# Routing and expert stage of a decoder kernel: overlapped rounds, regions per expert, rows scattered straight to the output

## The chip, the cores and the metric

The kernel runs on one core of one Trainium2 chip. The metric is the device time of one execution in microseconds. The engines are TensorE (PE: matmuls and transposes, PEld: its weight loads), VectorE (DVE), ScalarE (ACT), GpSimd (POOL) and SyncE (SP, which issues most of the DMAs). Each works through its own queue of instructions in order, and they meet at semaphores.

## The reference, cut to what matters

A decoder of two layers over x of 16 x 256 tokens by 256 features (4096 tokens, 32 tiles of 128 rows): a Mamba block, cross-attention, a quantized feed-forward block, self-attention, a second cross-attention, and last a transformer block with a mixture of 8 experts. All in float32. The change is in that last part:

```python
y = _layer_norm(x + _mha(x, Wqkv, bqkv, Wo, bo), g1, be1)
# _moe(y): every token goes to the one expert with the highest logit
logits = xf @ Wg.T                      # 4096 x 8
idx = jnp.argmax(logits, axis=-1)
for e in range(E):
    m = (idx == e)[:, None].astype(xf.dtype)
    h = jax.nn.relu(xf @ W1[e] + b1[e])     # 256 -> 1024
    out = out + m * (h @ W2[e] + b2[e])     # 1024 -> 256
z = _layer_norm(y + out, g2, be2)
x = x + z
```

## The kernel before, in words

`program` (line 3006) runs the stages one behind the other, each a `Stage` with its own buffers and semaphores and a block in which each engine has its program. `P` is 128, `D` 256, `NT` 32 tiles, `SLOTS` = 39. The second cross-attention leaves its result twice: in DRAM (`scratch`) and, read back in another order of tokens, in `dealt` in SBUF. `attention(..., "batch")` reads `dealt` and writes x + attention to `X`.

**`route`** (line 2579) sorts the tokens by expert. It takes 8 rounds of four tiles. In each, DVE copies the tiles to `yi` (line 2688), takes the statistics (`layer_norm_stats`, lines 98 to 108) and an inverse root by twelve small dependent operations (`inverse_root`, line 111), normalizes (line 2692), scales and shifts (lines 2694, 2696) and copies back to X (line 2698). PE transposes (line 2666), ACT copies the transposes out of PSUM (line 2657), PE makes the logits, 16 passes of 8 columns (line 2671), and DVE copies them out (line 2701), and waits for that before the next round. Behind the eight rounds DVE picks each token's expert, PE counts with two matmuls against a triangle and against ones (lines 2678, 2679), and DVE works out the position of every token: the rank within its expert plus the start of that expert's tiles, which needs the totals of all experts. Only then does POOL scatter the 32 tiles to `ysort` in DRAM (line 2648), 128 rows each, with one index a row. SP has filled `ysort` with zeros before that (line 2624), since each expert's rows are rounded up to whole tiles; 4096 rows and 8 experts need at most 39 slots of 128.

**`moe`** (line 2742) works through the 39 slots. SP fetches the slot's rows (`fetch`, line 2789) and, with the expert's number read into a register (line 2792), its `w1`, 1 MB (line 2793); two buffers of each. The `w2` of all experts, 8 MB, is fetched once, behind the first two slots' fetches (line 2800). PE goes: up projection of slot j (line 2952, 32 passes), transposes of slot j+1 (line 2939), down projection of slot j-1 (line 2964, 16 passes). It waits for all of `w2` ahead of slot 1. ACT applies bias and ReLU (line 2878), DVE copies the bias of the slot (line 2898) and does the layer norm of the result (`finish`, lines 2910 to 2914) in a single buffer `z`. POOL adds rows and second bias for a later slot (`start`, line 2833) and weighs the result (`weigh`, lines 2839 and 2845); DVE starts the next `finish` only when POOL has read `z`. SP stores each slot to `zsort` (line 2812). Behind the last slot POOL gathers 32 tiles from `zsort` by the positions (line 2861) and DVE adds them to `dealt` (line 2927).

**`store`** (line 2985) writes `dealt` to the output with 16 DMAs of SP (line 2995).

Between stages all engines meet at a barrier (`clear_semaphores`, line 63).

```python
with pe.Fori(0, ITER) as i:
    pe.wait_ge(yb_ready, i + 1)
    ...
    pe.wait_ge(yT_ready, (i + 1) * DC)
...
def body(j, k, n):
    up(j, k, n)
    turn_y(j + 1, (k + 1) % 2, n + k)
    down(j - 1, (k + 1) % 2)
```

Of the kernel before, what the change touches and what calls it, by code (L numbers as in the profile page):

```python
# [23 lines left out]
P = 128  # L24
D = 256
# [2553 lines left out]
def route(nc, A, ident, Y, ysort, pos, expert):  # L2579

    LT, E = 4, 8
    ITER = NT // LT
    ROUND = 12582912.0
    with Stage(nc, "route") as st:
        sb, ps, sem = st.sb, st.ps, st.sem
        wg = sb("wg", [P, DC, E])
        g1, be1 = sb("g1", [P, D]), sb("be1", [P, D])
        stats, mv, pad = sb("stats", [P, LT, 6]), sb("mv", [P, LT, 2]), sb("pad", [P, 1])  # L2590
        veps, guess, tmp, rstd = (sb(n, [P, LT]) for n in ("veps", "guess", "tmp", "rstd"))
        yi = sb("yi", [P, LT, D])
        yb, yT = sb("yb", [P, LT, D]), sb("yT", [P, DC, LT * P])
        logits = sb("logits", [P, NT, E])
        best = sb("best", [P, NT])
        chosen, rank = sb("chosen", [P, NT, E]), sb("rank", [P, NT, E])
        zeros = sb("zeros", [P, SLOTS // 3, D])
        before, ones = sb("before", [P, P]), sb("ones", [P, P])
        descend = sb("descend", [P, E])
        keep = sb("keep", [P, E, NT])  # L2600
        slot = sb("slot", [P, SLOTS])
        count, upto = sb("count", [P, E, NT]), sb("upto", [P, E, NT])
        tiles, end, base = sb("tiles", [P, E]), sb("end", [P, E]), sb("base", [P, E])
        ended = sb("ended", [P, SLOTS, E - 1])
        posf, expertf = sb("posf", [P, NT]), sb("expertf", [P, SLOTS])
        ps_t = [ps(f"t{k}", [P, LT * P]) for k in range(DC)]
        ps_l = ps("l", [P, LT, E])
        ps_rank, ps_count = ps("rank", [P, NT, E]), ps("count", [P, NT, E])

        loaded, zeroed, cleared, const_ready = sem("loaded"), sem("zeroed"), sem("cleared"), sem("const_ready")  # L2610
        yb_ready, turned, yT_ready = sem("yb_ready"), sem("turned"), sem("yT_ready")
        nstep, y_done = sem("norm_step"), sem("y_done")
        logits_ps, logits_ready = sem("logits_ps"), sem("logits_ready")
        step, chosen_ready, counted, pos_ready, scattered = (
            sem("dve_step"), sem("chosen_ready"), sem("counted"), sem("pos_ready"), sem("scattered"))
        block = st.block()

        @block.sync
        def _(sp):
            for dst, name in ((wg, "moe_wg"), (g1, "ba_g1"), (be1, "ba_be1")):  # L2620
                sp.dma_start(whole(dst), A[name]).then_inc(loaded, 16)
            sp.wait_ge(zeroed, 1)
# [3 lines left out]
            sp.wait_ge(loaded, 48)  # L2626
            sp.wait_ge(cleared, 48)

        @block.gpsimd
        def _(pool):  # L2630
            nc.gpsimd.memset(zeros[:, :, :], 0.0).then_inc(zeroed, 1)
            nc.gpsimd.memset(before[:, :], 1.0).then_inc(zeroed, 1)
            nc.gpsimd.memset(ones[:, :], 1.0).then_inc(zeroed, 1)
            nc.gpsimd.memset(keep[:, :, :], 1.0).then_inc(zeroed, 1)
            pool.wait_ge(zeroed, 4)
# [3 lines left out]
            nc.gpsimd.affine_select(out=keep[:, :, :], in_=keep[:, :, :], compare_op=ALU.is_ge, fill=0.0,  # L2639
                                    base=-1, pattern=[[0, E], [1, NT]], channel_multiplier=0).then_inc(const_ready, 1)  # L2640
            nc.gpsimd.iota(slot[:, :], [[1, SLOTS]], base=0, channel_multiplier=0,
                           allow_small_or_imprecise_dtypes=True).then_inc(const_ready, 1)
            nc.gpsimd.iota(descend[:, :], [[-1, E]], base=E, channel_multiplier=0,
                           allow_small_or_imprecise_dtypes=True).then_inc(const_ready, 1)
            pool.wait_ge(cleared, 48)
            pool.wait_ge(pos_ready, 1)
            for t in range(NT):
                nc.gpsimd.indirect_dma_start(
                    ysort, bass.IndirectOffsetOnAxis(ap=pos[:, t:t + 1], axis=0), Y[:, t, :], None).then_inc(scattered, 16)
            pool.wait_ge(scattered, 16 * NT)  # L2650

        @block.scalar
        def _(act):
            with act.Fori(0, ITER) as i:
                for c in range(DC):
                    act.wait_ge(turned, i * DC + c + 1)
                    nc.scalar.activation(yT[:, c, :], ps_t[c][:, :], ACT.Identity).then_inc(yT_ready, 1)

        @block.tensor
        def _(pe):  # L2660
            pe.wait_ge(loaded, 48)
            with pe.Fori(0, ITER) as i:
                pe.wait_ge(yb_ready, i + 1)
                for c in range(DC):
                    for t in range(LT):
                        mm = nc.tensor.transpose(ps_t[c][:, t * P:(t + 1) * P], yb[:, t, c * P:(c + 1) * P], ident[:, :])
                    mm.then_inc(turned, 1)
                pe.wait_ge(yT_ready, (i + 1) * DC)
                for t in range(LT):
                    for c in range(DC):  # L2670
                        mm = nc.tensor.matmul(ps_l[:, t, :], yT[:, c, t * P:(t + 1) * P], wg[:, c, :],
                                              start=(c == 0), stop=(c == DC - 1))
                mm.then_inc(logits_ps, 1)
            pe.wait_ge(chosen_ready, 1)
            pe.wait_ge(const_ready, 4)
            flat = lambda v: v[:, :, :].rearrange("p t e -> p (t e)")

            nc.tensor.matmul(flat(ps_rank), before[:, :], flat(chosen), start=True, stop=True).then_inc(counted, 1)
            nc.tensor.matmul(flat(ps_count), ones[:, :], flat(chosen), start=True, stop=True).then_inc(counted, 1)

        @block.vector
        def _(dve):
            dve.wait_ge(loaded, 48)
            ch = Chain(dve, nstep, per=1 + 3 * LT + ROOT_STEPS + 1)
            over = lambda v: v[:, :].rearrange("p (a d) -> p a d", a=1).broadcast_to([P, LT, D])
            with dve.Fori(0, ITER) as i:
                ch.start(i)
                ch.link(nc.vector.tensor_scalar(yi[:, :, :], Y[:, bass.ds(i * LT, LT), :], 1.0, None, ALU.mult))
                layer_norm_stats(nc, ch, yi, LT, stats, mv, pad)
# [450 lines left out]
```

## Time and profile before

| | us |
|---|---|
| median of 3 runs | 3882.99 |
| lowest, highest | 3862.26, 3892.85 |
| the profiled execution's own time | 3889.88 |
| its span (first to last instruction) | 3888.2 |
| PE busy in the span | 3032.6 (78%) |
| DVE busy | 2404.8 (62%) |
| ACT busy | 1623.6 (42%) |
| POOL busy | 1029.7 (26%) |
| mean granted clock of PE | 0.856 |

The profile is of one execution. Its times are microseconds from the start of the span. Busy shares are means over six very different stages; what is at stake here is the last 594 us. The granted clock is a share of PE's full speed, 2.4 GHz: it stands at 0.50 or 1.00 at any moment. "x4" in a row means four instructions told together, and what stands in brackets is the idle time before it and the engine that ended it.

### The profile page before, as it was taken

Reading aid. Unit: us, or ns where it says so; the run is one execution under the profiler, and the core shown is the slowest. Engines: PE = TensorE matmul, PEld = TensorE weight load, DVE = VectorE, ACT = ScalarE, POOL = GpSimd, SP = SyncE. Lnnn points to the kernel's source line nnn. Section 1 sums busy time; section 2 is a strip of 40 time slices with the busy share of each in tenths; the row PEclk is TensorE's granted clock in tenths of the full one; section 3 lists DMA queues with packets and bytes.
Section 4 is the critical chain, followed back from the end, with each engine's and each line's share of the span. In section 5 each row is a group of like instructions: output and inputs, shape, how many; then the busy total and the mean of one; then the engine's idle time right before and its main releaser. Section 6 shows DMA issues by size and latency. Waiting matters only on the chain. (4 is left out here: it accounts for less than half of the span.)

```text
span 3888.2 us, 61141 instructions
## 1 busy us (share of the span) xinstructions
PE 3032.6 (78%) x21548; PEld 2167.7 (56%) x21549; DVE 2404.8 (62%) x5743; ACT 1623.6 (42%) x3042; POOL 1029.7 (26%) x624
## 2 busy tenths in 40 slices
PE   3888888888689975775899999988995777328990
PEld 2666656566557752443555555545663665318990
DVE  4898898989834448995566666623443565513542
ACT  2666666666423333551354555433442232002330
POOL 1887887777700000000000000000000000032233
PEclk9888889888879997886799999967987999559995
DMA  3212121121120010001011111101122001025543
GB/s 112 88 44 87 43 87 60 70 87 44 44 71 16 14 45 3 1 1 38 12 20 24 19 19 18 19 5 60 39 44 55 17 17 34 30 114 201 180 170 91
DMA packets 79961, 208.40 MB, mean 54 GB/s; under 512 B 13343, under 2 KB 58655, under 8 KB 69767
## 3 DMA queue, kind: packets, MB, share of 16 engines
q1 hardware_dynamic: 76679, 197.18, 16.2%
q0 software_dynamic: 3072, 8.39, 0.7%
q8 instruction: 135, 2.21, 0.2%
q14 instruction: 75, 0.61, 0.0%
HBM read 152.51 MB, written 23.33 MB: 45 GB/s over the span
## 5 line engine op out<-in xcount | busy, mean ns | idle before, releaser
L354 POOL TENSOR_TENSOR mamba_u<-mamba_dtx,mamba_bc 128x1024 f32<-128x1024 f32 x256 | 598.4, 2360 | 127.8 <-PE mamba_ps_y L606 127.7
L439 ACT ACTIVATE mamba_ps_decay<-mamba_dt,mamba_a 128x256 f32<-128x256 f32 x1024 | 427.0, 464 | 182.8 <-DVE mamba_hc L516 130.8
L507 DVE TENSOR_TENSOR_SCAN mamba_ps_decay<-mamba_ps_decay,mamba_u 128x1024 f32<-128x1024 f32 x192 | 439.3, 2288 | 0.0
L1919 ACT ACTIVATE self_prob<-self_ps_t 128x1024 f32<-128x1024 f32 x256 | 255.5, 1023 | 215.7 <-DVE self_ps_t L2023 171.7
L2141 PE MATMUL self_ps_s<-self_qk 16*128 16x256 f32 x1968 | 302.9, 428 | 54.4 <-DVE self_top L2012 47.8
L2167 PE MATMUL self_ps_t<-self_qk 20*128 20x256 f32 x2048 | 314.1, 431 | 1.9 <-ACT self_prob L1919 1.9
L2012 DVE CUSTOM_DVE_ANT_0 self_sums<-self_ps_s,self_bias 128x256 f32<-128x256 f32 x492 | 179.3, 421 | 170.9 <-PE self_ps_s L2141 143.0
L1464 DVE TENSOR_REDUCE cross_top<-cross_ps_s 128x8 f32<-128x960 f32 x128 | 148.2, 1157 | 193.8 <-PE cross_ps_s L1582 193.8
L2141 PEld LDWEIGHTS self_ps_s<-self_qk 16*128 16x128 f32 x1968 | 181.0, 198 | 152.0 <-DVE self_top L2012 93.9
L606 PE MATMUL mamba_ps_y<-ident,mamba_hc 128*128 128x128 f32 x1536 | 201.9, 283 | 78.7 <-DVE mamba_hc L516 78.7
L516 DVE TENSOR_TENSOR mamba_hc<-mamba_ps_decay,mamba_bc 128x1024 f32<-128x1024 f32 x192 | 235.0, 1224 | 9.9 <-DVE mamba_ps_decay L507 2.6
L1857 POOL TENSOR_TENSOR self_ao<-self_part 128x512 f32<-128x512 f32 x16 | 20.4, 1276 | 811.8 <-DVE self_part L2040 811.8
L606 PEld LDWEIGHTS mamba_ps_y<-ident,mamba_hc 128*128 128x128 f32 x1536 | 177.3, 145 | 92.9 <-DVE mamba_hc L516 90.8
L1374 ACT ACTIVATE cross_prob<-cross_ps_t 120x2048 f32<-120x2048 f32 x64 | 120.2, 1877 | 232.1 <-PE cross_ps_t L1617 232.1
L2005 DVE TENSOR_REDUCE self_top<-self_ps_s 128x4 f32<-128x1024 f32 x123 | 150.4, 1223 | 88.1 <-PE self_ps_s L2141 88.1
L2167 PEld LDWEIGHTS self_ps_t<-self_qk 20*128 20x128 f32 x2048 | 187.8, 200 | 12.2 <-ACT self_prob L1919 5.9
L1323 POOL TENSOR_TENSOR X<-X,cross_bo 128x512 f32<-128x512 f32 x32 | 40.3, 1269 | 524.3 <-ACT cross_xn L1353 413.9
L1582 PE MATMUL cross_ps_s<-cross_kT,cross_q 16*128 16x120 f32 x2048 | 166.0, 306 | 10.2 <-DVE cross_top L1464 5.3
L1582 PEld LDWEIGHTS cross_ps_s<-cross_kT,cross_q 16*128 16x128 f32 x2048 | 143.2, 209 | 44.6 <-issue 22.5
L2952 PE MATMUL experts_ps_h<-experts_yT,experts_w 128*128 128x128 f32 x1248 | 150.8, 281 | 18.2 <-DMA experts_w<-in_moe_w_dram 18.2
L507 DVE TENSOR_TENSOR_SCAN mamba_u<-mamba_ps_decay,mamba_u 128x1024 f32<-128x1024 f32 x64 | 146.3, 2286 | 29.8 <-POOL mamba_u L354 20.5
L2952 PEld LDWEIGHTS experts_ps_h<-experts_yT,experts_w 128*128 128x128 f32 x1248 | 150.3, 197 | 20.7 <-DMA experts_w<-in_moe_w_dram 18.8
(416 smaller groups left out, 6403.0 us busy)
## 6 DMA issues: line engine op xcount, KB each, us to landing
mamba_bc<-mamba_rows SPq DMA_DIRECT2D x32, 2048.0 KB, 9.3
experts_w<-in_moe_w_dram SPq DMA_DIRECT2D x39, 1024.0 KB, 4.6
self_qk<-self_stage SPq DMA_DIRECT2D x128, 96.0 KB, 3.8
cross_q<-cross_q SPq DMA_DIRECT2D x32, 224.0 KB, 3.0
ysort<-route_zeros SPq DMA_DIRECT2D x3, 1664.0 KB, 11.0
X<-ysort SPq DMA_DIRECT2D x39, 128.0 KB, 2.0
zsort<-X SPq DMA_DIRECT2D x39, 128.0 KB, 1.7
X<-in_x_dram SPq DMA_DIRECT2D x1, 4096.0 KB, 14.1
```

The costliest lines, as they stand in the source:

```text
L354: nc.gpsimd.tensor_tensor(u[:, g % NU, :, :], dtx[k][:, m:m + 1, :].broadcast_to([P, Q, N]), bc[k][:, Q * q:Q * (q + 1), :], ALU.mult).the ...
L439: ins = nc.scalar.activation(decay_of(g)[:, s, :], dt[k][:, m, :], ACT.Exp, scale=a[:, m, Q * q + s:Q * q + s + 1])
L507: nc.vector.tensor_tensor_scan(flat(h_of(g)), flat(decay_of(g)[:, :, :]), flat(u[:, g % NU, :, :]), 0.0, ALU.mult, ALU.add).then_inc(h_rea ...
L516: nc.vector.tensor_tensor(hc_of(g), h_of(g), bc[k][:, NS + Q * q:NS + Q * (q + 1), :], ALU.mult).then_inc(hc_dve, 1)
L606: mm = nc.tensor.matmul(ps_y[:, r, :], hc_of(g)[:, j, r * P:(r + 1) * P], ident[:, :], start=False, stop=(q == QG - 1 and j == Q - 1), is_ ...
L1582: mm = nc.tensor.matmul(ps_s[:, jj, e * NK:(e + 1) * NK], q[a][i % QB][rows, c, t * P:(t + 1) * P], kT[a][rows, c, i * NK:(i + 1) * NK], s ...
L1919: nc.scalar.activation(prob[n % RING][:, 2 - 2 * e:4 - 2 * e, :, :].rearrange("p j a n -> p j (a n)"), ps_t[1 - e][:, :, :], ACT.Exp).then ...
L2005: nc.vector.tensor_reduce(top[i % 2][:, :, e:e + 2].rearrange("p t j -> p j t"), banks[:, :, :].rearrange("p j (t k) -> p j t k", t=LT), AX.X,
L2012: ins = nc.vector.tensor_tensor_reduce(out=sums[:, n % 2, jj * LT + t, :], in0=banks[:, jj, t * S:(t + 1) * S], in1=bias[:, t, :], scale=1 ...
L2141: mm = nc.tensor.matmul(banks[:, jj, t * S:(t + 1) * S], qk[a][i % RING][at:at + K_SCORE, 0, c, t * P:(t + 1) * P], qk[a][i % RING][at:at ...
L2167: mm = nc.tensor.matmul(ps_t[1 - e][:, j % 2, a * S:(a + 1) * S], qk[a][i % RING][at:at + K_FULL, 1 + s, c, kc * P:(kc + 1) * P], qk[a][i ...
L2952: mm = nc.tensor.matmul(ps_h[k][:, f * P:(f + 1) * P], w1[p][:, c, at:at + P], yT[:, c * P:(c + 1) * P], start=(c == 0), stop=(c == DC - 1))
```

## The change

- **`route`** takes the statistics of all 32 tiles at once, ahead of the rounds; ACT normalizes with them. It has 8 rounds of four tiles that overlap (two buffers). Each expert owns a region of 4096 + 128 rows in `rows` in DRAM, so a token's place is known when its own round is counted: the rank within the expert (matmuls against the triangle, against ones for earlier rounds, in `cum`, and for earlier tiles of the round) plus the region's start. POOL scatters each round's four tiles at once.
- A row has 257 elements: the 256 of y and the number of its token. For that the attention writes to `YI`, with rows of 257.
- Nothing is filled with zeros; SP writes 128 rows of padding behind each region's last row (token numbers that point at 128 spare rows of `scratch` and of the output), and one tile of padding for unused slots. A slot is found by `row_at`.
- `w2` is fetched by SP at the start of `route`.
- **`moe`**: POOL takes the token numbers out of the fetched rows, gathers the residuals x from `scratch` by them, adds residual, weighed result and bias, and scatters the rows of each slot to the output. The stores to `zsort`, the final gathers, `dealt`'s adds and `store` are gone. SP's and POOL's programs are written out for all slots.
- The output tensor has 128 spare rows, cut off by the host.

The diff, cut to its core (`after` is a wait that is left out where its value is not above zero):

```diff
-def route(nc, A, ident, Y, ysort, pos, expert):
+REGION = NT * P + P
+def route(nc, A, ident, YI, scratch, rows, expert, row_at, w2, w2_loaded):
...
         def _(sp):
+            for dst, name in loads:
                 sp.dma_start(whole(dst), A[name]).then_inc(loaded, 16)
-            for k in range(3):
-                sp.dma_start(ysort.rearrange("(s p) d -> p s d", p=P)[:, k * (SLOTS // 3):(k + 1) * (SLOTS // 3), :],
-                             zeros[:, :, :]).then_inc(cleared, 16)
+            sp.dma_start(whole(w2), A["moe_w2"]).then_inc(w2_loaded, 16)
...
+            sp.dma_start(rows[E * REGION:E * REGION + P, :], padding[:, :]).then_inc(padded, 16)
+            sp.dma_start(scratch[B * S:B * S + P, :], padding[:, 0:D]).then_inc(padded, 16)
+            sp.wait_ge(at_ready, 1)
+            for e in range(E):
+                at = sp.value_load(pad_at[0:1, e:e + 1], min_val=0, max_val=E * REGION - P)
+                sp.dma_start(rows[bass.ds(at, P), :], padding[:, :]).then_inc(padded, 16)
+            sp.wait_ge(padded, 16 * (E + 2))
...
         def _(pool):
-            pool.wait_ge(pos_ready, 1)
+            pool.wait_ge(id_ready, 1)
             for t in range(NT):
+                if t % LT == 0:
+                    pool.wait_ge(y_ready, t // LT + 1)
+                    pool.wait_ge(pos_ready, t // LT + 1)
                 nc.gpsimd.indirect_dma_start(
-                    ysort, bass.IndirectOffsetOnAxis(ap=pos[:, t:t + 1], axis=0), Y[:, t, :], None).then_inc(scattered, 16)
+                    rows, bass.IndirectOffsetOnAxis(ap=pos[:, t:t + 1], axis=0), YI[:, t, :], None).then_inc(scattered, 16)
...
         def _(act):
+            def normalized(c):
+                act.wait_ge(coef_ready, 1)
+                after(act, y_ready, c - 1)
+                for t in range(LT):
+                    n = c * LT + t
+                    ins = nc.scalar.activation(yn[c % 2][:, t, :], Y[:, n, :], ACT.Identity, bias=shift[:, n:n + 1],
+                                               scale=r1[:, n:n + 1])
+                ins.then_inc(normed, 1)
+            normalized(0)
+            normalized(1)
+            for c in range(CH):
+                for d in range(DC):
+                    act.wait_ge(turned, c * DC + d + 1)
...
+                    nc.scalar.activation(yT[c % 2][:, d, :], ps_t[c % 2][d][:, :], ACT.Identity).then_inc(yT_ready, 1)
+                if c + 2 < CH:
+                    normalized(c + 2)
...
         def _(dve):
+            layer_norm_stats(nc, ch, Y, NT, stats, mv, pad)
+            inverse_root(nc, link, mv, NT, veps, guess, tmp, r1)
...
+            affine(0)
+            for c in range(CH):
+                if c + 1 < CH:
+                    affine(c + 1)
+                if c:
+                    place(c - 1)
+                choose(c)
+            place(CH - 1)
+            dve.wait_ge(totalled, 1)
...
+            nc.vector.tensor_copy(row_at[:, :], rowf[:, :]).then_inc(at_ready, 1)
...
         def _(pe):
+            for c in range(CH):
+                pe.wait_ge(y_ready, c + 1)
...
+                for d in range(DC):
                     for t in range(LT):
...
+                if c:
+                    rank_of(c - 1)
+                pe.wait_ge(yT_ready, (c + 1) * DC)
...
+            rank_of(CH - 1)
...
-def moe(nc, A, X, ident, ysort, zsort, pos, expert, spare):
+def moe(nc, A, out, ident, scratch, rows, expert, row_at, spare, w2, w2_loaded):
...
+            def fetch(j, k):
+                at = sp.value_load(row_at[0:1, j:j + 1], min_val=0, max_val=E * REGION)
+                sp.dma_start(got[k][:, :], rows[bass.ds(at, P), :]).then_inc(y_loaded[k], 16)
...
-            sp.dma_start(whole(w2), A["moe_w2"]).then_inc(w2_loaded, 16)
...
             def refetch(j, k):
                 sp.wait_ge(y_turned, j + 1)
                 sp.wait_ge(base_ready, j + 1)
+                sp.wait_ge(token_ready, j + 1)
...
+            def start(j):
+                k, q = j % 2, j % RING
+                e = pool.value_load(expert[0:1, j:j + 1], min_val=0, max_val=E - 1)
+                pool.wait_ge(y_loaded[k], (j // 2 + 1) * 16)
+                after(pool, stored[q], j // RING * 16)
+                nc.gpsimd.tensor_copy(token[q][:, :], got[k][:, D:W]).then_inc(token_ready, 1)
                 nc.gpsimd.tensor_tensor(base[:, k, :].rearrange("p (a d) -> p a d", a=1),
-                                        y[:, k, :].rearrange("p (a d) -> p a d", a=1),
+                                        got[k][:, 0:D].rearrange("p (a d) -> p a d", a=1),
                                         b2[:, bass.ds(e, 1), :], ALU.add).then_inc(base_ready, 1)
+                pool.wait_ge(token_ready, j + 1)
+                nc.gpsimd.indirect_dma_start(xs[:, q, :], None, scratch,
+                                             bass.IndirectOffsetOnAxis(ap=token[q][:, 0:1], axis=0)).then_inc(gathered[q], 16)
+            def weigh(j):
+                q = j % RING
+                pool.wait_ge(gathered[q], (j // RING + 1) * 16)
+                nc.gpsimd.tensor_tensor(rest, xs[:, q, :], be2[:, :], ALU.add).then_inc(rest_ready, 1)
                 pool.wait_ge(normed, j + 1)
                 nc.gpsimd.tensor_tensor(z[:, :], z[:, :], g2[:, :], ALU.mult).then_inc(scaled, 1)
                 pool.wait_ge(scaled, j + 1)
-                nc.gpsimd.tensor_tensor(zout[:, k, :], z[:, :], be2[:, :], ALU.add).then_inc(zout_ready, 1)
+                pool.wait_ge(rest_ready, j + 1)
+                nc.gpsimd.tensor_tensor(zout[:, q, :], z[:, :], rest, ALU.add).then_inc(zout_ready, 1)
+                pool.wait_ge(zout_ready, j + 1)
+                if j:
+                    pool.wait_ge(stored[(j - 1) % RING], ((j - 1) // RING + 1) * 16)
+                nc.gpsimd.indirect_dma_start(out, bass.IndirectOffsetOnAxis(ap=token[q][:, 0:1], axis=0), zout[:, q, :],
+                                             None).then_inc(stored[q], 16)
+            start(0)
+            for j in range(SLOTS):
+                if j + 1 < SLOTS:
+                    start(j + 1)
+                weigh(j)
...
-            for t in range(NT):
-                dve.wait_ge(gathered[t % GB], 16 * (t // GB + 1))
-                nc.vector.tensor_tensor(X[:, t, :], X[:, t, :], gather[t % GB][:, :], ALU.add).then_inc(x_done, 1)
-def store(nc, X, out, dealt):
```

## Rows read from the trace of the kernel before

**Rows 1.** Busy time by stage: us, busy us of each engine (x instructions), clock, DMA share, GB/s.
```profile
3294.20:3436.20 142.00, 46.47 (x196) 41.60 (x196) 81.00 (x262) 9.57 (x16) 4.67 (x8) 0.50 0.12 38
...
3514.00:3805.00 291.00, 281.84 (x1914) 265.04 (x1914) 138.92 (x700) 96.83 (x341) 83.53 (x115) 0.98 0.47 166
```

**Rows 2.** The timeline of one routing round: start us, busy us, engine, line, operation.
```profile
3314.66 1.41 DVE L102 BATCH_NORM_STATS2 route_stats<-route_yi 128x6 f32<-128x256 f32 x4
...
3318.90 1.38 DVE L2692 TENSOR_SCALAR route_yi<-route_yi,route_mv,route_rstd 128x256 f32<-128x256 f32 x4
...
3322.85 1.97 PE L2666 MATMUL route_ps_t<-ident,route_yb 128*128 128x128 f32 x8 [9.78 <-DVE route_yb L2696]
...
3324.00 0.60 ACT L2657 ACTIVATE route_yT<-route_ps_t 128x512 f32<-128x512 f32 x1 [14.56 <-PE route_ps_t L2666]
...
3325.51 3.58 PE L2671 MATMUL route_ps_l<-route_wg,route_yT 128*128 128x8 f32 x16 [0.69 <-ACT route_yT L2657]
...
3329.93 0.69 DVE L2688 TENSOR_SCALAR route_yi<-X 128x1024 f32 x1 [0.43 <-DVE route_logits L2701]
```

**Rows 3.** The timeline at the edges of the routing and of its scatters.
```profile
3294.66 2.87 POOL L2631 MEMSET route_zeros<- 128x3328 f32 x1 [54.49 <-POOLq L46]
...
3436.28 1.17 POOL L2648 DMA_INDIRECT ysort<-X,pos  x1 [136.88 <-DVE pos L2733]
...
3475.71 0.96 POOL L2648 DMA_INDIRECT ysort<-X,pos  x1 [0.30 <-issue]
...
3482.26 0.84 SPq L2788 DMA_DIRECT2D experts_b<-in_moe_b_dram  x2
```

**Rows 4.** The timeline of TensorE: slot 1, and a later slot.
```profile
3513.97 6.63 PE L2952 MATMUL experts_ps_h<-experts_yT,experts_w 128*128 128x128 f32 x32 [16.35 <-DMA experts_w<-in_moe_w_dram]
...
3567.59 3.73 PE L2952 MATMUL experts_ps_h<-experts_yT,experts_w 128*128 128x128 f32 x32
```

**Rows 5.** DMA issues of the last stages: out<-in, engine, count, KB, median us to landing.
```profile
experts_w<-in_moe_w_dram SPq DMA_DIRECT2D x1, 25.7
...
ysort<-X,pos POOLq DMA_INDIRECT x32, 2.4
...
X<-zsort,pos POOLq DMA_INDIRECT x32, 2.7
```

**Rows 6.** The timeline of POOL in two successive slots.
```profile
3564.48 0.73 POOL L2839 TENSOR_TENSOR experts_z<-experts_z,experts_g 128x256 f32<-128x256 f32 x1 [4.77 <-DVE experts_z L2914]
...
3571.73 0.73 POOL L2839 TENSOR_TENSOR experts_z<-experts_z,experts_g 128x256 f32<-128x256 f32 x1 [4.63 <-DVE experts_z L2914]
```

**Rows 7.** The timeline behind the last matmul, and the store.
```profile
3797.76 0.42 DVE L2910 TENSOR_TENSOR experts_z<-experts_ps_z,X 128x256 f32<-128x256 f32 x1 [1.74 <-POOL X L2845]
...
3802.51 0.72 POOL L2845 TENSOR_TENSOR X<-experts_z,experts_be 128x256 f32<-128x256 f32 x1
...
3848.39 33.24 SPq L2995 DMA_DIRECT2D out_dram<-dealt  x16
```

**Rows 8.** The timeline of SyncE's fetches at the start of the experts.
```profile
3486.21 0.43 SPq L2789 DMA_DIRECT2D X<-ysort  x1
...
3487.45 0.35 SPq L2793 DMA_DIRECT2D experts_w<-in_moe_w_dram  x1
```

**Rows 9.** Busy time and clock of two other stretches, columns as in rows 1.
```profile
3496.00:3500.00 4.00, 1.63 (x15) 1.39 (x13) 0.00 (x0) 2.34 (x9) 0.00 (x0) 1.00 0.68 295
...
2535.00:2565.00 30.00, 28.18 (x174) 14.71 (x170) 7.08 (x30) 10.31 (x13) 0.00 (x0) 0.50 0.01 2
```

**Rows 10.** The timeline of VectorE beside POOL's operations and without.
```profile
3528.26 0.73 POOL L2839 TENSOR_TENSOR experts_z<-experts_z,experts_g 128x256 f32<-128x256 f32 x1 [35.56 <-DVE experts_z L2914]
...
3528.51 0.50 DVE L2898 TENSOR_SCALAR experts_b_slot<-experts_b 128x8 f32 x1 [0.34 <-issue]
...
3565.23 0.17 DVE L2898 TENSOR_SCALAR experts_b_slot<-experts_b 128x8 f32 x1 [0.82 <-issue]
...
3808.03 0.43 DVE L2927 TENSOR_TENSOR dealt<-dealt,X 128x256 f32<-128x256 f32 x1 [6.41 <-DMA X<-zsort,pos]
```

More of the change, by code:

```diff
@@ L2576, in _ @@
                 second_layer(i)
-def route(nc, A, ident, Y, ysort, pos, expert):
-    LT, E = 4, 8
-    ITER = NT // LT
+REGION = NT * P + P
+def route(nc, A, ident, YI, scratch, rows, expert, row_at, w2, w2_loaded):
+    E, LT, CH = 8, 4, NT // 4
+    W = D + 1
     ROUND = 12582912.0
+    DUMMY = float(E * REGION)
     with Stage(nc, "route") as st:
         sb, ps, sem = st.sb, st.ps, st.sem
[L2588 to L2597, printed above, removed]
-        before, ones = sb("before", [P, P]), sb("ones", [P, P])
[L2599 to L2615, printed above, removed]
@@ new lines, in route @@
+        Y = YI[:, :, 0:D]
+        wg, g1, be1, ids = sb("wg", [P, DC, E]), sb("g1", [P, D]), sb("be1", [P, D]), sb("ids", [P, NT + 1])
+        stats, mv, pad = sb("stats", [P, NT, 6]), sb("mv", [P, NT, 2]), sb("pad", [P, 1])
+        veps, guess, tmp, r1, shift = (sb(n, [P, NT]) for n in ("veps", "guess", "tmp", "r1", "shift"))
+        yn = [sb(f"yn{k}", [P, LT, D]) for k in range(2)]
+        yT = [sb(f"yT{k}", [P, DC, LT * P]) for k in range(2)]
+        best, picked, rank = sb("best", [P, 2, LT]), sb("picked", [P, LT, E]), sb("rank", [P, LT, E])
@@ new lines, in route @@
+        chosen = [sb(f"chosen{k}", [P, LT, E]) for k in range(2)]
+        some, cum = sb("some", [P, E]), [sb(f"cum{k}", [P, LT, E]) for k in range(2)]
+        before, ones = sb("before", [P, P]), sb("ones", [P, P])
+        descend, region = sb("descend", [P, E]), sb("region", [P, E + 1])
+        posf, pos = sb("posf", [P, LT]), sb("pos", [P, NT], I32)
+        padding = sb("padding", [P, W])
+        slot, which = sb("slot", [P, SLOTS]), sb("which", [P, E + 1])
+        total, tiles, end = sb("total", [P, E]), sb("tiles", [P, E]), sb("end", [P, E + 1])
@@ L2641, in _ @@
[L2641 to L2645, printed above, removed]
-            pool.wait_ge(pos_ready, 1)
+            for dst, pattern, base in ((slot, [[1, SLOTS]], 0), (descend, [[-1, E]], E),
+                                       (region, [[REGION, E + 1]], 0), (which, [[1, E + 1]], 0)):
+                nc.gpsimd.iota(dst[:, :], pattern, base=base, channel_multiplier=0,
+                               allow_small_or_imprecise_dtypes=True).then_inc(const_ready, 1)
@@ L2659, in _, with rank_of @@
         @block.tensor
         def _(pe):
[L2661 to L2664, printed above, removed]
+            flat = lambda v: v.rearrange("p t e -> p (t e)")
+            def rank_of(c):
+                pe.wait_ge(chosen_ready, c + 1)
+                pe.wait_ge(const_ready, 7)
+                if c:
+                    pe.wait_ge(cum_ready, c)
+                    after(pe, pos_ready, c - 1)
+                out = ps_r[c % 2]
+                nc.tensor.matmul(flat(out[:, :, :]), before[:, :], flat(chosen[c % 2][:, :, :]), start=True, stop=False,
+                                 skip_group_check=True)
+                nc.tensor.matmul(flat(out[:, :, :]), ones[:, :], flat(cum[c % 2][:, :, :]), start=False, stop=False,
+                                 skip_group_check=True)
+                for n in range(1, LT):
+                    mm = nc.tensor.matmul(flat(out[:, n:LT, :]), ones[:, :], flat(chosen[c % 2][:, 0:LT - n, :]), start=False,
+                                          stop=(n == LT - 1), skip_group_check=True)
+                mm.then_inc(ranked, 1)
@@ L3038, in program @@
                 self_attention(nc, A, X, ident)
-        store(nc, X, out, "moe" in stages)
 def layout(inputs):
```

272 lines of the change are left out of this document (121 added, 151 removed).

## The prediction

> **What bounds the kernel now.** I read the busy time by stage first: 142.0 us of routing with TensorE (PE) busy 33%, and 291.0 us of experts with PE busy 97% (281.84) [rows 1]. The change touches only what follows the last attention stage, 594 us of the span of 3888.2: these two and the stretches between and behind them, whose edges the next rows give: 46 us in which GpSimd (POOL) alone issues the 32 scatters, 32 us of start of the experts, 43 us in which POOL issues the 32 gathers of the results, and 39.8 us of store in which no engine computes.
>
> Then the order of time in one round of four tiles of the routing [rows 2]: the VectorE (DVE) chain, transposes at 3322.85, logits from 3325.51, the next round at 3329.93. One engine runs at a time, 16.0 us a round, 8 rounds. After them DVE places all tokens, POOL scatters from 3436.28, 32 in 40.4 us, and SyncE (SP) begins the experts at 3482.26 [rows 3]. The waits of PE show what starts the experts: up to 3513.97 it stands 16.35 us for the w2 weights, which take 25.7 us to land [rows 4, 5]. After that a slot of 128 rows is 7.25 us of PE with no wait; the same step of POOL comes 7.25 us later each time, 3564.48 and 3571.73 [rows 6]. At the end the last slot's chain leads to the gathers, then to the 16 stores [rows 7].
>
> **The routing.** Removed: DVE's copy in and out, 0.69 us each, the logits copy, and DVE's four normalizations, 1.38 us a round [rows 2], which go to ScalarE (ACT). The filling of the sorted array with zeros goes as well; it lay beside the first round and gives nothing. POOL's first operation is at 3294.66 [rows 3]; there I let the new routing begin, since its statistics no longer wait for the loads. Then:
> - Statistics of all 32 tiles: 32 x 0.35 = 11.3 us (four take 1.41). Aggregation and root take 2.83 for four tiles (3316.07 to 3318.90); 28 more aggregations at my value of 0.09 (bounds 0.05 to 0.2) 2.6, one product 0.2. DVE is done 16.9 us in [rows 2].
> - ACT normalizes four tiles. No such row; a 128x512 copy takes 0.60, so 0.38 is my value for 128x256 with its own coefficients, 1.5 us (1.2 to 2.4 for four). DVE's scale and shift take 2.55 (3320.28 to 3322.85). So the first tiles are ready after 21 us, and the first logits 6.4 us later, which is what a round takes from its transposes to its logits [rows 2]: 27.4 us.
> - The seven further rounds overlap. PE has 1.97 us of transposes, five rank matmuls of two passes (0.22 a pass, as the 16 of the logits take 3.58: 2.1 us) and 3.58 of logits: 7.7 us, with the hand-over 7.85. ACT's copies (0.60 each) lie beside the rank matmuls. DVE has 2.5 of scale and shift, 1.7 for the choice and 0.8 for the placing (eight and four small operations of about 0.2): 5.0, hidden. POOL has four scatters, 4 x 1.27 = 5.1 [rows 3], hidden. 7 x 7.85 = 55 us.
> - Behind the last logits: choice 1.1, rank 2.4, placing 0.9. The last indices stand at 27.4 + 55 + 4.4 = 86.8 us.
> - Then two branches. POOL: four scatters and 2.4 to land [rows 3, 5], 7.5 us. DVE and SP: 20 more DVE operations, 15 of 0.2 and five over 351 columns that I take at 0.45 (256 columns take 0.42 [rows 7]), 5.3 us; then SP writes the padding behind each of 8 regions, each at an index read into a register. A weight fetch with such an index goes out 1.24 us after the fetch ahead of it [rows 8]: 8 x 1.2 = 9.6 (0.7 to 1.6 each), and 2.4 to land. This branch is longer, 17.3 us, and the scatters are hidden under it.
> - From the last scatter's landing (3475.71 + 0.96 + 2.4) to the first SP instruction of the experts the old kernel took 3.2 us [rows 3, 5]. New routing: 86.8 + 17.3 + 3.2 = 107.3 us, against 3482.26 - 3294.66 = 187.6. **Saved: 80.3 us.**
>
> PE's clock decides the rounds. It was granted 0.50 (1.2 GHz) through the old routing [rows 1]. Against a rise in the new one: 30 us of the self-attention stage stood at 0.50 while PE worked 28.18 of them. For it: 4 us at the expert start had 1.00 (2.4 GHz) right behind the first run of matmuls [rows 9]. I stay at the level of the same stage. At 1.00 PE's round would be some 3.9 us, DVE and the hand-overs would set 5.3, and 18 us more would be saved.
>
> **The start of the experts.** w2 is now requested at the start of the routing; its 25.7 us lie beside the statistics and the first rounds. PE's wait ahead of slot 1, 16.35 us, goes. Slot 1 then ran 6.63 us where a warm slot takes 3.73 [rows 4], since PE had stood: 2.9 more. Against that, a fetch ahead of the first weights carries an index now, 0.7 us. **Saved: 18.6 us.**
>
> **The slots.** PE's work is the same, 7.25 us. SP drops the store and reads one more index, some 3 us in 7.25. POOL gets most. It had three adds or products of 0.73 a slot [rows 6]. New on it: the token's cast (128x1, my value 0.15, bounds 0.06 to 0.7), a gather and a scatter at 1.27 each, one more add, and the wait for the product ahead of the scatter, 0.15. In POOL's order the scatter has behind it the next slot's index read (0.36, bounds 0 to 0.8 by SP's), cast, base add, gather, and the add of the residual. Sum: 2 x 1.27 + 4 x 0.85 (each with its gap, 0.73 to 0.9) + 0.15 + 0.15 + 0.36 = 6.6 us in 7.25. Bounds: 6.0, or 8.1 with both indirect DMAs at 2.0. POOL's new waits are for landings: the gather is issued a slot ahead (2.7 us to land) and the scatter waited for is the slot's before (2.4) [rows 5]; both are done inside 7.25 us. DVE waits for POOL's product because z has one buffer: this loop of DVE and POOL takes 5.6 us where PE doesn't bound it, from the add at 3797.76 to the product's end at 3803.23 and the hand-over [rows 7]. Both 6.6 and 5.6 lie under 7.25, so **slots cost nothing more**; with that cover gone each 0.1 us costs 3.8 us over 38 slots.
>
> **The end.** 32 gathers, 32 adds and 16 stores go. After the last product, 3803.23, the old chain took until 3888.2 [rows 7]. Now: 0.2 hand-over, 1.0 of issue, 2.4 to land, 0.3 to finish: 3807. **Saved: 81 us** (79 to 83, the landing between 1 and 5). The output's rows are the same 4 MB, written beside the slots, where DMA is busy 47% [rows 1].
>
> **Free.** The attention writes into rows of 257 elements: the same element counts on POOL and DVE, bounds 0 to +1 us. DMAs of 1028 bytes a row instead of 1024: 0 to +0.5 us a landing, hidden but for the padding. The larger output and the host's cut cost no device time.
>
> **Sum.** 80.3 + 18.6 + 81 = 180 us. Made against the profiled execution: span 3888.2, its time 3889.9; it would take 3710. That execution is 6.9 us above the median of the runs, 3883.0; in terms of the median the forecast is 3883 - 180 = **3703 us**, a ratio of 0.954.
>
> **A rule that speaks against it.** DVE's small copy of the bias, line 2898, takes 0.17 us alone and 0.50 beside POOL: it started at 3528.51 and ended at 3529.01, as POOL's product from 3528.26 had ended (3528.99) [rows 10]. So a POOL operation can hold a DVE one until it is done. The Trainium skill ("SBUF — State Buffer", section "Who interferes with whom") says that a VectorE operation with two SBUF inputs, or in a two-port mode, and a GpSimd operation that reads SBUF exclude each other, the second to start waiting for the whole of the first; this row agrees. By it the nine small two-input operations of each layer norm could be held, each by up to one add of POOL. By the rows alone: the new POOL work stands beside DVE's chain, where the old stood behind it. But DVE's add of two SBUF tiles at 3808.03 takes 0.43 us while a gather is being issued [rows 10], so the indirect DMAs don't hold it. That makes rival A.
>
> **The rivals.**
> - A, a slot is bound by DVE and POOL together. The loop of 5.6 us stretches by what POOL has beside DVE's chain: two adds of 0.73 give 7.1 and stay hidden; with the gather (0.96), 5.6 + 2.4 = 8.0 a slot, 0.77 x 38 = 29 us lost: 3732. Indirect DMAs at 2.0 us give about the same. For it: the 0.50. Against: 0.43 beside a gather. It decides from a stretch of 1.65 us, or POOL work of 7.25.
> - B, PE's clock rises in the rounds: 3685, as above.
> - C, slower than before: the scatter to the output. POOL issues slot j's only when slot j-1's has landed, and the next slot's work stands behind that wait. If rows landed late under the weights' 1 MB a slot, a slot would be landing plus 1 us of issue. From 6.2 us of landing it costs; from 10.9 (a slot of 11.9, 4.7 x 38 = 180) it eats all; 13 us would give 3960. For it: w2's 25.7 us, a big transfer. Against: 2.4 and 2.7 us for this size [rows 5], and the old slots stored beside the same weights without a wait of PE.
> - D, the routing doesn't overlap as written: a round waits for the placing or for ACT and takes, say, 12 us: 7 x 4.2 = 29 us lost, 3732. The order in the code speaks against it: ACT is two groups ahead and everything has two buffers.
>
> **How the numbers follow.** Forecast 0.48, B 0.22, A 0.17, D 0.08, C 0.03, 0.02 for other mishaps. The range: low end B with 10 us off for the padding at half my price, 3675; high end A's 29 us nearly doubled, 3755. A difference of 1% (39 us: 3844 and 3922) is about what a measurement of this kernel can tell from no change. Only C, or A and D together and doubled, reach 3844: faster 0.95, same 0.02, slower 0.03.
>
> **What the changed profile would show.** Routing right: clock 0.50, rounds of 7.9 us, scatters in fours between them, SP's eight padding writes last. Start right: no wait of PE over 6 us after the first weights. Slots right: up projections every 7.25 us, POOL issuing some 6.6 us of each. End right: one scatter, then nothing, 4 us behind the last product. Wrong would be: a slot of 8 us with small DVE operations of 0.3 to 0.9 (A), POOL waiting for the scatter's landing (C), rounds of 5.3 us with clock 1.00 (B), PE waiting for ACT or the placing (D).

## The result, and the profile after

The changed kernel takes 3711.4 us (median of 4 runs, 3707.1 to 3722.8) against 3873.8 (4 runs), a ratio of 0.958, 95% interval 0.953 to 0.963. The forecast was 3703, 0.954. The profiled execution took 3712.65 us, its span is 3710.9.

Busy time by stage, the kernel after (columns as in [rows 1]): statistics; first round; seven rounds; what follows them; start of the experts; slots 1 to 38; the end.
```profile
3273.20:3289.10 15.90, 0.00 (x0) 0.00 (x0) 15.35 (x81) 0.01 (x1) 1.34 (x9) 0.53 0.98 389
3289.10:3300.10 11.00, 5.51 (x25) 5.14 (x26) 4.92 (x6) 7.18 (x14) 0.00 (x0) 0.50 0.61 252
3300.10:3350.20 50.10, 50.03 (x239) 49.94 (x238) 28.90 (x90) 18.18 (x34) 26.59 (x26) 0.50 0.19 66
3350.20:3374.70 24.50, 2.73 (x12) 2.63 (x12) 7.40 (x31) 0.00 (x0) 6.53 (x7) 0.50 0.23 83
3374.70:3390.90 16.20, 6.11 (x37) 5.51 (x37) 0.92 (x2) 1.95 (x8) 4.48 (x7) 0.63 0.68 256
3390.90:3701.20 310.30, 289.50 (x1914) 262.55 (x1914) 141.89 (x700) 97.71 (x345) 193.16 (x265) 0.99 0.49 172
3701.20:3710.90 9.70, 0.00 (x0) 0.00 (x0) 0.00 (x0) 0.00 (x0) 1.03 (x1) 0.50 0.04 14
```
The third line answers to the first of [rows 1]: PE, busy 33% before, is busy 50.03 of 50.10 us at the same clock of 0.50. The sixth answers to the second of [rows 1]: PE had 97% of its time, now 93%.

The timeline of two rounds, kernel after (against [rows 2]):
```profile
3321.40 1.95 PE L2792 MATMUL route_ps_t<-ident,YI 128*128 128x128 f32 x8
...
3323.14 0.47 PE L2777 MATMUL route_ps_r<-route_chosen,route_before 128*128 128x32 f32 x2
...
3323.88 2.07 ACT L2667 ACTIVATE route_yn<-YI,route_shift,route_r 128x256 f32<-128x256 f32 x4
...
3325.13 3.56 PE L2801 MATMUL route_ps_l<-route_wg,route_yT 128*128 128x8 f32 x16
...
3327.20 0.97 POOL L2654 DMA_INDIRECT rows<-YI,route_pos  x1 [1.95 <-DVE route_pos L2729]
...
3328.55 1.95 PE L2792 MATMUL route_ps_t<-ident,YI 128*128 128x128 f32 x8
```
A round is 7.15 us (3321.40 to 3328.55), PE has no wait in it, and ACT, DVE and the scatters lie beside it.

The timeline of two slots of the experts, kernel after (against [rows 6]):
```profile
3497.27 0.73 POOL L2906 TENSOR_TENSOR experts_z<-experts_z,experts_g 128x256 f32<-128x256 f32 x1 [2.22 <-DVE experts_z L2973]
...
3498.07 0.73 POOL L2909 TENSOR_TENSOR X<-experts_z,X 128x256 f32<-128x256 f32 x1
...
3499.08 1.03 POOL L2913 DMA_INDIRECT out_dram<-X,experts_token  x1 [0.28 <-POOL X L2909]
3500.11 0.21 POOL L2892 CAST experts_token<-experts_got 128x1 int32<-128x1 f32 x1
3500.25 0.73 POOL L2893 TENSOR_TENSOR X<-experts_got,experts_b 128x256 f32<-128x256 f32 x1
...
3501.04 0.42 DVE L2969 TENSOR_TENSOR experts_z<-experts_ps_z,X 128x256 f32<-128x256 f32 x1 [3.02 <-PE experts_ps_z L3019]
...
3501.78 0.34 SPq L2858 DMA_DIRECT2D experts_got<-rows  x1
...
3504.45 0.44 PE L2994 MATMUL experts_ps_y<-ident,experts_got 128*128 128x128 f32 x2
3504.52 0.41 DVE L2973 TENSOR_SCALAR experts_z<-experts_z,experts_mv,experts_rstd 128x256 f32<-128x256 f32 x1
...
3505.62 3.71 PE L3019 MATMUL experts_ps_z<-w,X 128*128 x16 [0.73 <-issue]
...
3505.81 0.72 POOL L2909 TENSOR_TENSOR X<-experts_z,X 128x256 f32<-128x256 f32 x1
...
3509.37 0.42 DVE L2969 TENSOR_TENSOR experts_z<-experts_ps_z,X 128x256 f32<-128x256 f32 x1 [3.44 <-PE experts_ps_z L3019]
```
Here a slot is no longer 7.25 us: from the up projection of slot 2 (3398.22) to that of slot 38 (3682.25) a slot is 7.89. The rows show a loop over two slots. Slot j's product (3498.07) has the scatter, the cast and the base add of slot j+2 behind it in POOL's order. Only when that add is done may SP fetch the rows of slot j+4 into the same buffer (3501.78); they have landed 2.6 us later (2.3 in the median), PE transposes them (3504.45), and only then comes the down projection that stands behind the transposes in PE's order (3505.62), whose result DVE normalizes for POOL's next product. Once around: 11.30 us from the product to DVE's add at 3509.37, 3.48 from such an add to the norm (3501.04 to 3504.52), 1.29 to the product (3505.81): 16.1 us for two slots, 15.8 by the mean. The kernel before, the same steps:
```profile
3565.29 0.73 POOL L2845 TENSOR_TENSOR X<-experts_z,experts_be 128x256 f32<-128x256 f32 x1
...
3566.38 0.72 POOL L2833 TENSOR_TENSOR X<-X,experts_b 128x256 f32<-128x256 f32 x1 [0.36 <-issue]
...
3567.35 0.34 SPq L2789 DMA_DIRECT2D X<-ysort  x1
```
There the fetch went out 2.06 us after the product had started, now 3.71.

The late rows do not show as a wait of the transposes. PE's waits in 280 us of slots, and its register read for the down projection in the slot above, kernel after:
```profile
PE experts_ps_z L3019 <- issue: 12.0, 26, 0.7
PE experts_ps_y L2994 <- DMA experts_got<-rows: 0.2, 1, 0.2
```
```profile
L3013 PEldq TENSOR_LOAD <-expert x1: 306/306/306, 3504.5 to 3504.5; - x1
```
In this slot the last piece of the rows landed at 3504.40, just as the up projection ended, so the transposes started on time. But `down` reads its expert's number into a register (line 3013), and in PE's order this read stands behind the wait for the rows. It starts at 3504.54, and the down projection follows 1.1 us after it. In the old kernel the read was done while the up projection ran. From the transposes to the down projection PE now takes 0.80 us in the mean of 36 slots, where it took 0.22: 0.58 of the 0.64 us that a slot has grown.

**Where the time went.** From the first routing work to the end, 593.5 us became 437.7:

| stretch | before | after | saved | forecast |
|---|---|---|---|---|
| routing, to SP's first instruction of the experts | 187.6 | 101.6 | 86.0 | 80.3 |
| from there to the up projection of slot 2 | 41.9 | 23.5 | 18.4 | 18.6 |
| 36 slots | 260.8 | 284.0 | -23.2 | 0 |
| from the up projection of slot 38 to the end | 103.3 | 28.7 | 74.6 | 81 |
| sum | 593.6 | 437.8 | 155.8 | 180 |

The two spans differ by 177.3. The other 21.5 us lie ahead of the changed code: its first work starts at 3294.7 in one profile and 3273.2 in the other. In the twelve profiles of the kernels of this study with the change, all with the same instructions up to there, it starts between 3258.6 and 3300.7; the old kernel's 3294.7 lies in that range, so these 21.5 us cannot be counted as a gain of the change. So the experiments below are compared from the first statistics of the routing to the end ("the part": 437.7 us here) and by the mean of 36 slots, not by their whole time.

### The profile page after: what moved, and what is told of

Read it like the earlier page. It is cut to its first block and busy times, and to the rows that moved or that the text cites. A ratio compares the mean times of both kernels' runs of the same rounds, so it can differ in the third digit from the quotient of the medians.

```text
span 3710.9 us, 61059 instructions
## 1 busy us (share of the span) xinstructions
PE 3025.8 (82%) x21618; PEld 2167.4 (58%) x21627; DVE 2370.0 (64%) x5654; ACT 1639.4 (44%) x3074; POOL 1112.2 (30%) x748
## 3 DMA queue, kind: packets, MB, share of 16 engines
q1 hardware_dynamic: 63383, 184.11, 15.8%
## 5 line engine op out<-in xcount | busy, mean ns | idle before, releaser
L2167 PE MATMUL self_ps_t<-self_qk 20*128 20x256 f32 x2048 | 304.0, 419 | 1.8 <-ACT self_prob L1919 1.8
L344 POOL TENSOR_TENSOR mamba_u<-mamba_u,mamba_bc 128x1024 f32<-128x1024 f32 x64 | 150.6, 2353 | 35.5 <-DVE mamba_u L507 35.4
L3019 PE MATMUL experts_ps_z<-w,X 128*128 x624 | 144.5, 385 | 13.2 <-issue 12.0
```

The source lines that it names most:

```text
L344: nc.gpsimd.tensor_tensor(hc_of(g), h_of(g), bc[k][:, NS + Q * q:NS + Q * (q + 1), :], ALU.mult).then_inc(hc_pool, 1)
L2167: mm = nc.tensor.matmul(ps_t[1 - e][:, j % 2, a * S:(a + 1) * S], qk[a][i % RING][at:at + K_FULL, 1 + s, c, kc * P:(kc + 1) * P], qk[a][i ...
```

## The experiments

Theory Y: the loop above sets the slot. Theory A, the forecast's rival: POOL and DVE hold each other's operations, or POOL has too much work. In the changed kernel a slot takes 7.89 us and the part 437.7; PE alone needs 7.25. Where no timed ratio is given, an experiment was executed once, under the profiler.

**e_order.** POOL's order; moves the scatter only.
```
-start(j+1): cast, base add, gather(j+1);  weigh(j): rest, z*g2, product, scatter(j)
+gather(j+1); rest, z*g2, product(j); cast, base add(j+2); scatter(j)
```


> POOL's order in the experts: the cast and the base add of slot j+2 stand ahead of the scatter of slot j, the gather of j+1 behind it. Theory Y (a slot is bound by a loop through memory: DVE's norm, POOL's product, scatter 1.03, cast, base add, SP's next fetch of rows, 2.4 us of landing, PE's transposes, down projection, DVE again; 15.8 us for two slots): 1.3 us leave a loop of 15.8 us that needs 14.5 for PE alone, so a slot falls from 7.89 us to 7.25 to 7.3, some 23 us off, about 3688. Theory A (POOL's and DVE's operations hold each other, or POOL has too much work): the same work in another order, a slot stays at 7.8 to 7.9, 3711 within 5 us.

A slot takes 7.51 us, the part 426.2. Timed, the ratio to the kernel before is 0.958 (0.953 to 0.963), no lower than the change's own; the stretch ahead of the change varies by more than the 11.5 us gained. The slot lies between what Y and A expected. Of 0.64 us, 0.38 went with the scatter's place; the other 0.26 are taken up in e_rest.

**e_three.**
```
-got = [.. for k in range(2)];   fetch(j + 2, j % 2)
+got = [.. for k in range(3)];   fetch(j + 3, j % 3)
```


> Three buffers for the fetched rows, the fetch one slot further ahead; every operation and POOL's order unchanged. Theory Y: the fetch leaves the loop altogether, a slot at 7.25 us, some 24 us off, about 3687; PE's waits for the rows go to nothing. Theory A: a slot stays at 7.8 to 7.9 us, 3711 within 5.

A slot takes 7.69 us, the part 432.2, timed 0.961 (0.957 to 0.966). Neither theory expected that. PE's waits in this kernel, 210 us of slots:
```profile
PE experts_ps_h L3009 <- DMA experts_w<-in_moe_w_dram: 7.0, 14, 1.1
```
The rows are early, and from the transposes to the down projection PE takes 0.22 us again; now the weights come late. SP issues them behind the row fetch, which still waits for the base add.

**e_norest.** Leaves out the addition of be2.
```
-rest = xs + be2;  zout = z + rest
+zout = z + xs
```


> Leaves out one addition: the offset be2 of the last layer norm is not added, so POOL has one add of 0.74 us less in each slot. A memset of POOL behind its last waits marks the time at which they end. Theory Y: that add lies in POOL's idle time ahead of DVE's norm, so a slot stays at 7.85 to 7.9 us. Theory A: POOL has 0.8 us less in a slot and stands beside DVE's chain less, a slot at 7.25 to 7.5 us, 15 to 24 us off. The mark tells of the end: at about 3703.7 if the last scatter's landing is seen at once and the rest of the 9.7 us is behind the program, at 3708 or later if POOL's wait for the landing takes it.

A slot takes 7.93 us, 0.03 above Y's range, the part 440.7. The small operations of DVE, the kernel after and e_norest:
```profile
L122 DVE TENSOR_TENSOR experts_tmp<-experts_guess 128x1 f32<-128x1 f32 x99 | 17.5, 177 | 3.4
```
```profile
L122 DVE TENSOR_TENSOR experts_tmp<-experts_guess 128x1 f32<-128x1 f32 x96 | 15.3, 159 | 3.3
```
A seventh of POOL's busy time (0.73 of 4.9 us a slot) and what holding there was are gone, and the slot is no shorter: A does not set it. There was little to go: over the three lines of the inverse root DVE was held 0.07 us a slot in the changed kernel. And the end, e_norest:
```profile
3731.72 1.02 POOL L2911 DMA_INDIRECT out_dram<-X,experts_token  x1 [0.28 <-POOL X L2907]
3734.38 0.31 POOL L2921 MEMSET experts_z<- 128x256 f32 x1 [1.64 <-DMA out_dram<-X,experts_token]
```
POOL's wait for the landing had ended 2.66 us after the issue began; the span ends at 3741.4, 6.7 us behind the last operation of the program. What fills them is POOL's drain at the end of the stage's block (line 46). In the kernel after, and in the kernel before from 3840 on:
```profile
L46 POOLq DRAIN  x1: 6434/6434/6434, 3704.2 to 3704.2; - x1
```
```profile
L46 POOLq DRAIN  x2: 41/2944/5847, 3842.3 to 3848.4; - x2
L46 SPq DRAIN  x1: 7/7/7, 3888.0 to 3888.0; - x1
```
The old kernel had a drain of 5.85 us too, but it began at 3842.3, beside the last gathers' landings and adds, which ended at 3847.2; behind the store came only SP's, of 7 ns. The change makes POOL's scatter the last work of the kernel, and its drain stands open behind it.

**e_spreg.**
```
-wait y_turned, base_ready, token_ready;  at = value_load(row_at[j+2]);  dma
+at = value_load(row_at[j+2]);  wait y_turned, base_ready, token_ready;  dma
```


> SP reads the row index of the fetch into its register ahead of its waits, and not behind them. Theory Y: some 0.5 to 0.8 us leave the loop of two slots, a slot 7.5 to 7.65 us instead of 7.89, 9 to 15 us off. Theory A: no change, 7.85 to 7.9 us.

A slot takes 7.65 us, the part 431.0: 0.47 us are off two slots, at the edge of Y's range, and against A.

**e_three_w1.** e_three, and `wait h_ps(j); fetch_w1(j+2)` ahead of the row fetch.

> As e_three (three row buffers), and SP asks for the weights of slot j+2 as soon as slot j's up projection is done, ahead of the row fetch instead of behind it. Theory Y2 (both fetches, rows and weights, start too late because SP issues them one behind the other, behind POOL's base add; e_three freed the rows alone, and PE then waited for the weights): with both free a slot is 7.25 to 7.35 us instead of 7.69. Theory A2 (what is left over 7.25 in e_three is VectorE's small operations held beside POOL's additions, 0.1 to 0.6 us a slot): a slot stays at 7.6 to 7.7.

A slot takes 7.38 us, the part 421.4, and PE has no wait for weights. That is between the two ranges: Y2 holds for 0.31 us of the slot, 0.14 is left. In this kernel DVE's small operations are held 0.95 us a slot, and ACT waits 64 us in 280 for the bias copy behind them, where it waits 32 in e_rest. That fits A2 for the remainder; no run takes the holding out of this kernel.

**e_rest.** e_order, and POOL's `rest` of slot j+1 ahead of the scatter of j, its gather a slot earlier.

> As e_order, and POOL's add of the residual for slot j+1 stands right behind the base add, ahead of the scatter, where VectorE has none of its operations with two SBUF inputs; gathers are issued a slot earlier. In e_order those of VectorE were held 0.64 us a slot in all, and ScalarE then waited for the bias copy behind them. Theory A2 (this holding is what leaves e_order at 7.51): a slot at 7.25 to 7.3 us, the mean of the two operations L122 and L123 back at 159 ns. Theory Y2 (the late fetches are): the base add comes no earlier than in e_order, a slot stays at 7.45 to 7.55.

A slot takes 7.25 us, the part 415.1. POOL and DVE in e_order, first, and in e_rest:
```profile
3504.21 1.05 POOL L2919 DMA_INDIRECT out_dram<-X,experts_token  x1 [0.16 <-issue]
...
3506.55 0.74 POOL L2908 TENSOR_TENSOR X<-X,experts_be 128x256 f32<-128x256 f32 x1
3506.70 0.61 DVE L123 SCALAR_TENSOR_TENSOR experts_tmp<-experts_tmp,experts_veps 128x1 f32<-128x1 f32 x1
...
3507.74 0.16 DVE L123 SCALAR_TENSOR_TENSOR experts_tmp<-experts_tmp,experts_veps 128x1 f32<-128x1 f32 x1
```
```profile
3492.72 0.72 POOL L2908 TENSOR_TENSOR X<-X,experts_be 128x256 f32<-128x256 f32 x1
...
3494.95 0.97 POOL L2901 DMA_INDIRECT X<-scratch,experts_token  x1 [0.31 <-issue]
3495.39 0.16 DVE L122 TENSOR_TENSOR experts_tmp<-experts_guess 128x1 f32<-128x1 f32 x1
```
DVE's two-input operation takes 0.61 us when POOL's addition has started 0.15 us ahead of it, 0.16 beside the issue of a gather. The means of the operations of lines 122 and 123 are 224 and 307 ns in e_order, 160 and 160 in e_rest. So what e_order left, 0.26 us a slot, was A's holding. It was not hidden in the changed kernel: there it was 0.07 us a slot, and the new order of e_order raised it to 0.6. Nor is it apart from the loop, which runs through DVE's norm: 0.13 of the 0.26 still stood between PE's transposes and the down projection (0.35 us against 0.22), and the rest about the start of the up projection, where PE waits for ACT, and ACT for the bias copy behind the norm.

**e_best.** e_rest and e_spreg.

> e_rest and e_spreg together: base add ahead of the scatter, residual add ahead of it too, the row index read into SP's register ahead of its waits. Both theories: a slot at 7.25 to 7.3 us, 36 slots 261 to 263 us, the time some 24 us below that of the changed kernel, 3687 (3675 to 3700).

A slot takes 7.25 us, the part 415.1, as in e_rest alone: e_spreg's half microsecond is worth nothing once PE sets the slot. Timed 3697 us (3673 to 3717), ratio 0.957 (0.951 to 0.963); its profiled execution began the part at 3296.7, near the late end. The part is 22.6 us shorter than the change's; the timed ratios, 0.957 and 0.958, do not show it.

**e_w2late.** w2's load behind the first two weight fetches.

> Undoes one part: the 8 MB of w2 are asked for behind the first two weight fetches of the experts, as before. If the early load gives what was forecast (18.6 us): PE stands some 16 us ahead of slot 1, and from the first up projection to the third it takes 17 to 20 us longer than the 14.3 of the changed kernel. Rival: the routing gives some of it back when w2 isn't loaded beside it (statistics and loads of the start earlier), then under 15 us.

PE in this kernel:
```profile
3393.31 6.00 PE L3007 MATMUL experts_ps_h<-experts_yT,experts_w 128*128 128x128 f32 x32 [1.84 <-DMA experts_w<-in_moe_w_dram]
3417.04 6.08 PE L3007 MATMUL experts_ps_h<-experts_yT,experts_w 128*128 128x128 f32 x32 [17.52 <-DMA w<-in_moe_w_dram]
```
From the first up projection to the third it takes 33.3 us against 14.3: 19.0 more. The routing ahead of it took the same 110.7 us, so the rival falls.

**e_scatlate.**
```
-if t % LT == 0: wait y_ready, pos_ready (t // LT + 1)
+wait y_ready, pos_ready (CH), once ahead of the loop
```


> Undoes one part: POOL waits for the positions of all 32 tiles before its first scatter. Theory (as in the forecast: four scatters a round lie beside PE's round, and POOL's branch ends under SP's padding): 28 scatters of 1.27 come behind the rounds, 35.6 us, of which POOL's head start over SP's branch hides some 10: from the start of the routing to the experts' first up projection 133 to 139 us instead of 110.7, rounds unchanged at 7.15. Rival (the scatters beside the rounds slow these): rounds of 6.9 us or less without them, and 20 us or less in all.

It takes 139.0 us to the first up projection, 28.3 more; rounds of 7.15 us as before. The scatters cost the rounds nothing.

**e_serial.**
```
-affine(c + 1); place(c - 1); choose(c)
+choose(c); affine(c + 1); place(c)
```


> VectorE does a round's scale and shift of the next group behind the choice of this one, so that the rounds overlap less; the same operations in another order. Theory (the gain of the routing is the overlap; PE's 7.15 us cover DVE's work): PE stands for the choice (1.1) and scale and shift (some 2.1) in each round: rounds of 9.5 to 10.8 us, 17 to 26 us more in all. Rival (PE's rounds are set by something else than the order of DVE): 7.2 to 8 us.

Rounds take 11.48 us, and it is 30.2 us more to the first up projection, above my figure: PE stood 4.17 us a round, for the seven small operations of the choice and the counts and for scale and shift, 1.22 us each.

**e_bestpads.** e_best, four padding writes from ACT's queue.

> e_best, and four of the eight padding writes go out from ScalarE's queue instead of SP's. The eight took SP 8.4 us; four beside four take 4.2 to 4.5, so from the start of the routing to the first up projection 106 to 107 us instead of 110.6, if ScalarE's register reads are no slower than SP's; slots at 7.25 us. Whole: some 4 us under e_best from the start of the routing on, 411 us against 415.1. Rival: POOL's branch (its last scatter at 3359.4 with 2.7 to land, 12 us ahead of the experts' first SP instruction) or the landing sets the end: 1 us or less.

It takes 107.3 us to the first up projection against 110.4 in e_best (3.1 of the 4 expected), a slot 7.25, the part 410.6. Timed 3693.4 us (6 runs), ratio 0.952 (0.947 to 0.957), the best of the study; the interval overlaps the change's own, and the 27.1 us between the parts are the traces' finding, not the timing's.

## Why the prediction came out, and which step failed

- **The routing**: right in kind, 5.7 us too dear. The first logits came 26.9 us in (27.4 forecast), the rounds took 7.15 us at clock 0.50 (7.85), because each group of matmuls starts under the end of the one ahead (the rank matmuls at 3323.14, the transposes' end at 3323.35), with no hand-over between rounds; SP's padding took 8.4 us for eight (9.6) and was last, as said. e_serial shows that the overlap makes the rounds, e_scatlate that the scatters are hidden. Rivals B and D fell by the rows: clock 0.50, and no wait of PE in the rounds.
- **The start**: 18.4 against 18.6; e_w2late gives 19.0.
- **The slots: the step that failed** is "slots cost nothing more". I added up POOL's work (6.6 us) and the loop of DVE and POOL (5.6), both under 7.25, and both held: POOL is busy 4.9 us a slot and still stands idle (2.22 us above) until DVE's norm is done. What I did not follow is who waits for an operation in the middle of POOL's order. The base add lets SP fetch, the fetch lets PE transpose, and the down projection, with its register read, stands behind the transposes. I had even written that the scatter has the next slot's cast and base add behind it, and left that waiter out. Against [rows 6] 1.09 us came ahead of the base add and 0.56 between it and the fetch, where the old kernel's clean 7.25 says only that there was some slack; it cost 0.64 us a slot, 23.2 in all. (The 0.56 is SP's read of the row index, which e_spreg moves ahead of the wait.) e_order, e_three with e_three_w1, and e_spreg each shortened that chain at another place, and each shortened the slot. PE's own register read was not moved in any run; what that alone would give stays open.
- **Rival A** named the time (8.0 us a slot) and the wrong cause. Its mechanism exists, but held DVE for only 0.07 us a slot in the changed kernel; it was worth 0.26 us a slot in e_order, whose order brought more of it. e_norest shows the first, e_rest the second. The Trainium skill ("SBUF — State Buffer", section "Who interferes with whom") says that whichever operation starts first keeps the shared ports for its whole duration; the 0.61 us row agrees. The 0.16 us row shows that a gather's issue did not hold DVE.
- **The end**: 74.6 instead of 81. "0.3 to finish" was the second step that failed: it measured 7.0 us, of them 6.43 of POOL's drain. The old kernel did not pay for this behind its store, so it is a cost of putting a GpSimd DMA last. Issue and landing together took 2.5 us, not 1.0 + 2.4, since the 2.4 of [rows 5] counts from the start of the issue; another 0.6 us came between the last up projection and the last product. What sets the drain's length no run shows.
- **Rival C** is false: the scatter to the output landed in 2.5 us.
- **Luck**: the sum was 24 us too high (180 for 155.8), yet the time is 8 us off. By the medians the change saved 162.4 us, 17.6 less than forecast, and the old kernel's own median came out 9.2 lower than the 3883.0 that the forecast started from. Both differences come with the stretch ahead of the change, which varies by more than the misses: the forecast looks better than its steps were.
- **Slips in its sums**: rivals A and D together and doubled give 116 us, 3819, and do not reach 3844, so only C speaks for "same" or "slower"; half the price of the padding is 4.8 us and not 10; ten rank passes of 0.22 are 2.2 us and not 2.1.

## What to carry to other kernels

An engine with idle time left can still be late: for each instruction put into an in-order queue, list what is queued behind it, who waits for that, and follow that chain around until it closes, here over two slots, four engines and the DMA queues; compare its length with the bound's, not the engine's busy share. A register read behind a wait belongs to the chain: on SP it cost 0.56 us here, on PE it kept the down projection 1.1 us behind it. Look also at what ends the kernel: an engine's drain that was hidden behind other work shows when its work comes last. In a loop that several chains bound nearly equally, cutting one shows the next, so a cure worth half of what it should be does not refute the cause. And compare edits on the stretch that they touch, when the rest of the program varies by more than they are worth.

## What was not expected of the hardware

The same instructions ahead of the change took 3258.6 to 3300.7 us in twelve profiles, with a mean granted clock of 0.886 over the span in the shortest (e_rest) and 0.871 to 0.873 in the four longest. The 400 us from 2400 had 0.88 in e_rest, 0.81 in e_three. It does not go by the chip alone: e_rest and e_best ran on the same one, and began the changed part at 3258.6 and 3296.7. What sets the clock in a given run stays open; no experiment was made on it.

POOL's drain at the end of a block that issued indirect DMAs took 5.85 us in the old kernel's experts and 6.43 in the new one's, longer than such a DMA's issue and landing together (2.5 us); behind the scatters of the routing it took 2.7 in both.
